# Counting edges with step columns of the sources and one comparison for a group's targets

**Profile.** How to read it: one execution, slowest core, us unless ns; L and a number is a source line. 1 busy time by engine, 2 the same in 40 slices (tenths; PEclk the granted TensorE clock), 3 DMA queues, 4 the chain that set the end, 5 groups by cost and what they waited for, 6 DMA issues and landing times. The chain is left out here.

```text
span 909.2 us, 13301 instructions
## 1 busy us (share of the span) xinstructions
PE 758.6 (83%) x4016; PEld 556.3 (61%) x4039; DVE 481.9 (53%) x1302; ACT 275.6 (30%) x575; POOL 120.4 (13%) x123
## 2 busy tenths in 40 slices
PE   4767879998999899989999899777788468869990
PEld 3333336686678667865768799646445234668880
DVE  5888884245433543351162222368969985523345
ACT  1466544514351435123022122101036440112320
POOL 4000001010101010105024000260000000500004
PEclk9999999999999999999999999988889778989995
DMA  9900001000300030003126525330002000196612
GB/s 348 371 13 0 0 1 47 0 1 1 139 1 1 0 140 1 1 1 138 40 88 220 197 110 200 110 129 1 0 1 93 0 1 1 58 336 220 221 35 86
DMA packets 31155, 76.20 MB, mean 84 GB/s; under 512 B 2938, under 2 KB 21507, under 8 KB 27139
## 3 DMA queue, kind: packets, MB, share of 16 engines
q1 hardware_dynamic: 29186, 70.34, 21.5%
q0 software_dynamic: 1920, 5.25, 1.8%
HBM read 60.52 MB, written 15.06 MB: 83 GB/s over the span
## 5 line engine op out<-in xcount | busy, mean ns | idle before, releaser
L1393 PE MATMUL mps<-q_T,ff_w 128*128 128x128 f32 x800 | 99.4, 282 | 9.5 <-issue 9.4
L1393 PEld LDWEIGHTS mps<-q_T,ff_w 128*128 128x128 f32 x800 | 96.9, 197 | 15.4 <-issue 14.4
L1712 PE MATMUL gps<-ff_w,att_T 128*128 128x256 f32 x400 | 92.7, 381 | 0.1
L1393 PE MATMUL mps<-normed_T,ff_w 128*128 128x512 f32 (+1 forms) x288 | 82.9, 443 | 2.7 <-DVE normed_T L837 2.7
L1393 PE MATMUL mps<-ff_w,arena 128*128 128x256 f32 x360 | 79.0, 381 | 4.3 <-ACT arena L570 4.3
L1712 PEld LDWEIGHTS gps<-ff_w,att_T 128*128 128x128 f32 x400 | 73.4, 191 | 9.0 <-ACT att_T L737 0.5
L1393 PEld LDWEIGHTS mps<-ff_w,arena 128*128 128x128 f32 x360 | 68.2, 190 | 14.2 <-ACT arena L570 5.4
L1471 PE MATMUL gps<-graph 128*128 128x512 bf16 (+1 forms) x342 | 63.9, 318 | 14.6 <-DVE graph L907 9.4
L1171 DVE TENSOR_SCALAR att_T<-mps,moe_b 128x128 f32<-128x128 f32 x100 | 32.5, 348 | 74.3 <-PE mps L1393 74.3
L1393 PEld LDWEIGHTS mps<-normed_T,ff_w 128*128 128x128 f32 x288 | 44.8, 193 | 39.8 <-issue 36.2
L737 ACT ACTIVATE att_T<-mps,moe_b 128x128 f32<-128x128 f32 x100 | 33.3, 365 | 110.7 <-PE mps L1393 110.7
(11 more groups left out here) (343 smaller groups left out, 1194.9 us busy)
## 6 DMA issues: line engine op xcount, KB each, us to landing
ff_w<-in_moe_w SPq DMA_DIRECT2D x16, 1024.0 KB, 7.0
ff_w<-in_moe_w SPq DMA_DIRECT2D x32, 512.0 KB, 5.6
ff_w<-in_ff_w SPq DMA_DIRECT2D x8, 1024.0 KB, 11.9
expert_out<-arena SPq DMA_DIRECT2D x36, 128.0 KB, 1.7
mix_w<-in_mix_w SPq DMA_DIRECT2D x4, 1024.0 KB, 4.9
expert_in<-arena SPq DMA_DIRECT2D x1, 3456.0 KB, 25.8
expert_out<-arena SPq DMA_DIRECT2D x1, 3456.0 KB, 30.3
graph<-expert_in SPq DMA_DIRECT2D x1, 2432.0 KB, 10.8
```

What stands on the lines that cost most here:

```text
L1393: ins = pe.matmul(out[:, c:c + w], lhsT, rhs[:, c:c + w], start=(n == 0), stop=(n == len(pairs) - 1))
L1712: ins = pe.matmul(gps[:, 512:512 + D], hid_chunk[:, j, :], wd[:, j, :], start=(j == 0), stop=(j == J - 1))
```

**Old kernel.**

- median of 3 runs: 911.03 us (910.99 to 914.13)
- profiled execution: its time / its span: 910.98 us / 909.2 us
- busy in the span: TensorE, VectorE, ScalarE: 758.6, 481.9, 275.6 us
- the counting's matmuls (L1471): first at 26.0 us, last at 130.4 us
- VectorE, sources (L907): 176 of mean 381 ns, 59.9 us in all
- VectorE, targets (L905): 88 of mean 252 ns, 22.2 us in all
- ScalarE, squares (L593) and relu (L602): 88 of 394 ns and 88 of 387 ns in the first 150 us
- granted TensorE clock by 10 us from 50 us on: 0.83, 1.00, 0.89, 0.94, 0.83, 1.00, 0.83, 1.00

**Task.**

```python
src = randint(key2, (20000,), 0, 625); dst = randint(key3, (20000,), 0, 625)
o = argsort(dst, stable=True); src, dst = src[o], dst[o]

def gat_layer(x, src, dst, W, a_s, a_d, b):      # three of these
    h = x @ W
    e = leaky_relu((h @ a_s)[src] + (h @ a_d)[dst], 0.2)
    m = segment_max(e, dst, 625)
    p = exp(e - m[dst])
    coef = p / (segment_sum(p, dst, 625)[dst] + 1e-16)
    return segment_sum(coef[:, None] * h[src], dst, 625) + b
# _L1_gnn_ref does the same per head with W_u, W_v on the same src, dst
```

**Change tried.**

`hot_src` no longer holds a one-hot row per edge but a step: VectorE writes 2 where the index is at most the source (a comparison and a multiplication in one instruction) for the even columns, and ScalarE writes sign(src + 0.5 - index), so +1 or -1, for the odd ones, each 128x640. The difference of neighbouring entries is then twice the one-hot row in both cases. `hot_dst` is written for all four columns of a group by one VectorE comparison over 128x4x128 with both inputs broadcast; it has two halves of four slots, so it may run a group ahead of TensorE, which picks the half by a register. At the end of a block ScalarE copies PSUM to `row1` and so frees it, VectorE subtracts neighbours from there, and takes `no_edge` from the result. The factor 2 is taken out when ScalarE copies the turned counts. The number of matmuls, groups and blocks stays the same. (In the diff the declaration of the semaphores, which loses `squared` and gains `counted`, is left out.)

```diff
         count_room = flat(count_src)[0:EP]
         at_least = count_room[:, 0:NT * ET // 2].bitcast(BF16).rearrange("p (b t) -> p b t", b=NT)
-        hot_src, hot_dst = (count_room[:, c:c + EG * n // 2].bitcast(BF16).rearrange("p (s n) -> p s n", s=EG)
-                            for c, n in ((NT * ET, NP), (NT * ET + EG * NP // 2, P)))
+        hot_src = count_room[:, NT * ET:NT * ET + EG * NP // 2].bitcast(BF16).rearrange("p (s n) -> p s n", s=EG)
+        hot_dst = count_room[:, NT * ET + EG * NP // 2:NT * ET + EG * (NP // 2 + P)].bitcast(BF16).rearrange("p (s n) -> p s n", n=P)
         unused = [k_exp[:, 0, 0:N], k_exp[:, 1, 0:N], q_T[:, 0, 0:N], q_T[:, 1, 0:N], row1[:, 0:N]]
-        squares = count_room[:, NT * ET + EG * (NP + P) // 2:][:, 0:P].bitcast(BF16).rearrange("p (u n) -> p u n", u=2)
-        minus_dst = count_room[:, NT * ET + EG * (NP + P) // 2 + P:][:, 0:ET]
+        above_src = count_room[:, NT * ET + EG * (NP // 2 + P):][:, 0:ET]
         gat_pre = prob[:, 0:KD, :]
         xn_tok = gat_out[:, :, 0:D]
         zero_x = prob2[:, 0, 0:D]
...
             act.activation(gat_in[:, 1, :], gps[:, 0:NP], ACT.Copy).then_inc(S["normT_act"], 2)
             turn_no = act.alloc_register("act_hot_turn")
-            pair_no = act.alloc_register("act_hot_pair")
-            act.reg_mov(turn_no, 0)
-            act.reg_mov(pair_no, 0)
+            act.reg_mov(turn_no, 1)
             def count_block(b):
...
                 with act.Fori(first, last) as g:
                     for u in range(2):
                         c = bass.ds(g * EG + 2 * u + 1, 1)
-                        act.activation(squares[:, u, :], iota[0:EP, P * b:P * (b + 1)], ACT.Square, bias=minus_dst[:, c])\
-                            .then_inc(S["squared"], 1)
-                    for u in range(2):
                         act.reg_add(turn_no, turn_no, 2)
-                        act.reg_add(pair_no, pair_no, 1)
-                        free, now = act.snap(turn_no), act.snap(pair_no)
-                        act.wait_ge(S["hot_free"], free)
-                        act.wait_ge(S["squared"], now)
-                        act.activation(hot_dst[:, 2 * u + 1, :], squares[:, u, :], ACT.Relu, scale=-1.0, bias=ones[0:EP, 0:1])\
+                        act.wait_ge(S["hot_free"], act.snap(turn_no))
+                        act.activation(hot_src[:, 2 * u + 1, :], iota[0:EP, :], ACT.Sign, scale=-1.0, bias=above_src[:, c])\
                             .then_inc(S["hot_act"], 1)
-                    act.wait_ge(S["hot_act"], now)
+                act.wait_ge(S["count_filled"], b + 1)
+                if b:
+                    act.wait_ge(S["counted"], b)
+                act.activation(row1[:], gps[:, 0:NP], ACT.Copy).then_inc(S["count_kept"], 1)
             def counts_turned():
                 for l in range(NT):
                     act.wait_ge(S["countT_filled"], l + 1)
-                    act.activation(count_src[:, l, :], count_bank(l), ACT.Copy).then_inc(S["countT_kept"], 1)
+                    act.activation(count_src[:, l, :], count_bank(l), ACT.Copy, scale=0.5).then_inc(S["countT_kept"], 1)
             def gat_rows(l):
                 for i in range(NT):
...
             link(dve.tensor_copy(edge_f[:], edge_i[:]))
             for b in range(NT):
                 dve.tensor_scalar(at_least[:, b, :], edge_f[:, 1, :], float(P * b), None, ALU.is_ge).then_inc(S["at_least_ready"], 1)
-            dve.tensor_scalar(minus_dst, edge_f[:, 1, :], -1.0, None, ALU.mult)
+            dve.tensor_scalar(above_src, edge_f[:, 0, :], 0.5, None, ALU.add)
+            dve.memset(count_dst[:, :, NP - 1:NP], 0.0)
             def normalise_first(dst, r, n):
...
             turn_no = dve.alloc_register("dve_hot_turn")
             dve.reg_mov(turn_no, 0)
+            half_no = dve.alloc_register("dve_hot_half")
+            dve.reg_mov(half_no, 0)
             def count_block(b):
                 first = dve.value_load(span_i[0:1, 0, b:b + 1], min_val=0, max_val=EGN - 1)
                 last = dve.value_load(span_i[0:1, 1, b:b + 1], min_val=1, max_val=EGN)
                 with dve.Fori(first, last) as g:
-                    for s in range(EG):
-                        dve.reg_add(turn_no, turn_no, 1)
+                    dve.reg_alu(half_no, half_no, EG, ALU.bitwise_xor)
+                    half = dve.snap(half_no, min_val=0, max_val=EG)
+                    for s in range(0, EG, 2):
+                        if s == 0:
+                            dve.reg_add(turn_no, turn_no, 1)
+                            dve.wait_ge(S["hot_free"], dve.snap(turn_no))
+                            dve.tensor_tensor(hot_dst[:, bass.ds(half, EG), :],
+                                              iota[0:EP, None, P * b:P * (b + 1)].broadcast_to([EP, EG, P]),
+                                              edge_f[:, 1, bass.ds(g * EG, EG)][:, :, None].broadcast_to([EP, EG, P]), ALU.is_equal)
+                        dve.reg_add(turn_no, turn_no, 1 if s == 0 else 2)
                         dve.wait_ge(S["hot_free"], dve.snap(turn_no))
-                        c = bass.ds(g * EG + s, 1)
-                        if s % 2 == 0:
-                            dve.tensor_scalar(hot_dst[:, s, :], iota[0:EP, P * b:P * (b + 1)], edge_f[:, 1, c],
-                                              None, ALU.is_equal)
-                        dve.tensor_scalar(hot_src[:, s, :], iota[0:EP, :], edge_f[:, 0, c], None, ALU.is_equal)\
+                        dve.tensor_scalar(hot_src[:, s, :], iota[0:EP, :], edge_f[:, 0, bass.ds(g * EG + s, 1)], 2.0, ALU.is_le, ALU.mult)\
                            .then_inc(S["hot_ready"], 1)
                 score_weights(b)
-                dve.wait_ge(S["count_filled"], b + 1)
-                dve.tensor_copy(count_dst[:, b, :], gps[:, 0:NP])
-                dve.tensor_scalar(no_edge[:, b, :], gps[:, 0:NP], 0.0, NOEDGE, ALU.is_equal, ALU.mult).then_inc(S["count_kept"], 1)
+                dve.wait_ge(S["count_kept"], b + 1)
+                dve.tensor_tensor(count_dst[:, b, 0:NP - 1], row1[:, 0:NP - 1], row1[:, 1:NP], ALU.subtract).then_inc(S["counted"], 1)
+                dve.wait_ge(S["counted"], b + 1)
+                dve.tensor_scalar(no_edge[:, b, :], count_dst[:, b, :], 0.0, NOEDGE, ALU.is_equal, ALU.mult)
             score_jobs = [(l, n, k) for l in range(GAT) for n in range(2) for k in range(KD)]
...
             for h, b0, b1 in ((0, 0, 3), (1, 3, NT)):
                 ins = pe.matmul(mps[0:1, 512 * h:512 * h + (b1 - b0) * ET], ones_b[:], blocks[:, b0 * ET:b1 * ET], start=True, stop=True)
             ins.then_inc(S["block_counts"], 1)
-            pe.sem_inc(S["hot_free"], EG)
-            turn_no = pe.alloc_register("pe_hot_turn")
+            pe.sem_inc(S["hot_free"], EG + 1)
             pair_no = pe.alloc_register("pe_hot_pair")
-            pe.reg_mov(turn_no, 0)
+            half_no = pe.alloc_register("pe_hot_half")
             pe.reg_mov(pair_no, 0)
+            pe.reg_mov(half_no, 0)
             def count_block(b):
                 first = pe.value_load(span_i[0:1, 0, b:b + 1], min_val=0, max_val=EGN - 1)
...
                 for c, w in ((0, 512), (512, P)):
                     pe.matmul(gps[:, c:c + w], zero_b[:, 0:P], zero_b[:, 0:w], start=True, stop=False, skip_group_check=True)
                 with pe.Fori(first, last) as g:
+                    pe.reg_alu(half_no, half_no, EG, ALU.bitwise_xor)
+                    half = pe.snap(half_no, min_val=0, max_val=EG)
                     for s in range(EG):
-                        pe.reg_add(turn_no, turn_no, 1)
-                        ready = pe.snap(turn_no)
-                        if s % 2:
+                        if s % 2 == 0:
                             pe.reg_add(pair_no, pair_no, 1)
-                            by_act = pe.snap(pair_no)
-                        pe.wait_ge(S["hot_ready"], ready)
-                        if s % 2:
-                            pe.wait_ge(S["hot_act"], by_act)
+                            pe.wait_ge(S["hot_ready"], pe.snap(pair_no))
+                        else:
+                            pe.wait_ge(S["hot_act"], pe.snap(pair_no))
                         for c, w in ((0, 512), (512, P)):
-                            ins = pe.matmul(gps[:, c:c + w], hot_dst[:, s, :], hot_src[:, s, c:c + w],
+                            ins = pe.matmul(gps[:, c:c + w], hot_dst[:, bass.ds(half + s, 1), :][:, 0, :], hot_src[:, s, c:c + w],
                                             start=False, stop=False, skip_group_check=True)
                         ins.then_inc(S["hot_free"], 1)
                 for c, w in ((0, 512), (512, P)):
```

(4 more changed lines are left out.)

**Predicted.** The prediction took the counting loop to bound all engines, VectorE setting the pace before and ScalarE after. From 911.0 us, minus 8 us for faster groups, plus 2.5 us for block ends, it reached 905.5 us, range 897 to 915 us.

**Effect.** Change in run time: +0.4%.

The changed kernel is slower, by a little: 913.99 us as the median of 20 runs (909.97 to 919.48) against 911.07 us for 20 runs of the kernel before (906.25 to 914.36), a ratio of 1.004 (95% interval 1.0021 to 1.0059). In a later set of runs it was at 1.0055 (1.0027 to 1.0083). The profiled execution took 909.97 us, which is the fastest of its 20, so its end flatters the change; the counting stage has to be read by itself.

A forecast was written before the change was run, and what follows sets the result against it.

The forecast's parts named there:

- the 2.5 us of the ends: Block ends: VectorE waits for ScalarE's 0.8 us copy, subtracts and compares; about 0.5 us more each, 2.5 us in five blocks.
- 8 us of gain: Counting loop: of 44 groups, 32 at full clock save 0.25 us each, 8 us in all.
- with waits I expect 1.4 us for a group: Counting loop at full clock: ScalarE becomes slowest at 1.35 us a group, just ahead of TensorE; 1.4 us with waits.
- The work that was taken from VectorE: Counting loop: four comparisons leave VectorE, one 512-element tensor_tensor of at most 0.69 us comes; VectorE then needs 1.2 us a group.
- The parts at half clock: Counting loop behind gaps between blocks: some 12 groups take 2.13 us whoever feeds them, and nothing is gained.
- The strongest way to the other side: TensorE's sequencer: register-addressed weights cost 0.1 us for each of eight matmuls, 0.45 us more a group, kernel at 928 us.

**Why the prediction was wrong.**

**The forecast.** 905.5 us was forecast, by a faster counting loop; the kernel got 0.4% slower (0.2 to 0.6%). The main cause is that a group of four edge columns still takes 1.67 us at full clock (1.65 us before, 1.40 us forecast), so nothing pays for what the change adds: 0.54 us at the end of each of five blocks, 2.7 us in all, and a later first column in a block, 2.4 and 1.8 us over the five blocks in the two traces of the changed kernel. (With the targets written by two comparisons into fixed slots, so that neither the wide comparison nor the choice of a half stands ahead of the first column, this was within 0.2 us of the kernel before, and the whole kernel was at 1.0011 of it, 0.9991 to 1.0031.) The forecast had the 2.5 us of the ends, nothing for the openings, and 8 us of gain that didn't come.

**The step that failed: "with waits I expect 1.4 us for a group."** It took each engine's work by itself and the slowest of them as the pace. Two things were missing. First, the sign's size: an activation of 640 elements took 0.82 us, and 0.73 to 0.74 us from start to start where ScalarE didn't wait, so 1.48 us for two and not 1.35 (the forecast took 0.78 and 0.68 us from an activation of 625 elements that has a per-partition bias too). The copy of the same size at a block's end, which has no such bias, took 0.70 us. The Trainium skill, in "ScalarE: Activation LUTs", section "What ACT_TABLE_LOAD costs", gives about 280 ns plus 0.833 ns an element where the bias is a pointer operand, and 186 ns plus the same for immediates. An estimate by it is 0.81 us for the sign and 0.72 us for the copy, and the trace agrees to 0.02 us. Second, and larger with 0.19 us a group, the loop between the engines: ScalarE may write a slot only when TensorE has freed it, there are four slots, and TensorE's own turn of the loop got longer.

How the 1.67 us comes about can be followed in single starts of the changed kernel. ScalarE begins the first sign of a group at 63.47 us and the second at 64.20 us, which ends at 65.02 us. TensorE's fourth column waits for it (its weight load starts at 65.17 us). From its last weight load of a group to the first of the next TensorE needs some 0.77 us (63.54 to 64.29 us, 65.18 to 65.96 us), where before the change it was 0.48 us (62.31 to 62.79 us), part of it a wait for VectorE. The register and branch steps of its sequencer take 0.44 us of the 0.77, the largest of them these:

```profile
L1461 PEldq COMPARE_BRANCH  x44: 83/215/247, 28.5 to 135.3; - x44
...
L1463 PEldq FUSED_REGOPS  x44: 87/88/108, 27.2 to 134.0; - x44
...
L1471 PEldq FUSED_REGOPS  x176: 60/64/74, 27.5 to 135.1; - x176
```

(Each row gives the shortest, median and longest step in ns; the branch is 215 ns before the change too, the choice of the half, 88 ns, and the address steps, 64 ns, are new in this form; four steps of 94 ns a group that the kernel before had there are gone.) Then come one column of 0.27 us and the second, whose slot the next sign waits for. That cycle is 3.3 us long and spans two groups. Three runs bear it out. With signs over half the columns the group took 1.58 us, with TensorE's weights at a fixed address 1.51 us (1.60 us in two of the five blocks), and with one column of targets compared in place of four it stayed at 1.68 us. So the pace is set by ScalarE's long signs and TensorE's register steps together, through the four slots; that more slots would free it was not tried. The forecast looked for the gain in VectorE's work; the length of VectorE's comparison no longer mattered to the pace.

**The work that was taken from VectorE.** It was sized right. The comparison of four columns takes 0.69 us and VectorE's busy time fell by 15.1 us. As the group before was paced by VectorE and the group after by the other two, nearly all of that turned into waiting. In one place it didn't: in block 1 the last groups at full clock took 1.85 us before the change (33.45 to 35.31 us; VectorE waited 0.22 us for TensorE in each) and 1.67 us after, some 0.7 us won in four groups. The forecast took 1.65 us for the pace of every block; why block 1 was slower stays open.

**The parts at half clock gain nothing.** The forecast took 2.13 us for such a group, whoever feeds it. They lose: block 2, with the same mean clock of 0.92, took 21.90 us and not 20.62. Its first two groups, the first at half clock and the second in part, took 4.19 us (56.76 to 60.95 us) and not 3.65 (54.20 to 57.85 us). And its first column comes 0.81 us later after the block's opening (TensorE waits 4.69 us for it and not 3.88), as the comparison of four columns stands ahead of the first source step: VectorE needs 0.99 us from the start of the comparison to the end of that step, and needed 0.55 us before. The remaining 0.4 us isn't accounted for. Not every block begins at half clock either: block 4 had full clock throughout, before and after, and went from 14.35 to 15.24 us, 0.6 us of it at its opening.

**The end of a block.** 0.5 us more each was forecast, 2.5 us in all. With VectorE reading PSUM itself again TensorE's wait at the last block's end fell from 2.58 to 2.04 us, three of the four gaps between blocks by 0.53 to 0.55 us, and the wait in the fourth from 2.96 to 2.42 us: 2.7 us in all. This step was right.

**The strongest way to the other side** was TensorE's register-addressed weights, put at 928 us by an extra 0.1 us for each of eight matmuls, which would make a group 0.45 us longer. The mechanism is there, its size was too large: the group with fixed weights is 0.07 to 0.16 us shorter.

**The traces and the times.** In the first pair of traces the changed kernel loses 7.1 us up to the attention scores. Of them 1.2 us stand ahead of the counting, where the same 12 warming matmuls took 5.06 us and not 3.83 (4.45 to 5.12 us in the other kernels' traces), and 1.5 us are the 20 matmuls behind the last block, partly at half clock. The remaining 4.4 us are the blocks, 4.0 us, and the end of the last one, 0.5 us; they are near the 0.4% of the timed runs, 3.6 us. The profiled execution then ends 1.0 us before that of the kernel before, as the half-clock stretches behind 500 us fell otherwise; a second trace of the same kernel ended 8.4 us after it. Both traces of the changed kernel have the half clock behind the last block (6.12 and 6.27 us for the 20 matmuls), and the one of the kernel before hasn't (4.58 us). Whether that comes with the change stays open: there is one trace of the latter.

**What to carry to other kernels.**

Work that three engines pass on through a ring of slots need not be paced by the busiest of them: add up the cycle from one slot's release to the next (producer's whole duration, the consumer's turn of its loop, the signal), divide by the groups it spans, and compare that with each engine's own sum. An address in a register on the consumer lets one producer run ahead, and here it lengthened the cycle that the other producer stood in. When a loop is entered several times, count what stands ahead of its first turn as well. And when a wait moves from one engine to another, ask what else was a reading away from being the limit; here the new limit stood 0.02 us from the old one.

**What the runs showed of the hardware.**

- A loop's closing branch on TensorE's weight queue took 215 ns at the median (83 to 247), on VectorE 56 ns and on ScalarE 45 ns. The Trainium skill, "Advanced Engine Details and Errata", section "Control Flow Timing", gives about 108 ns for a compare-and-branch; here the measured times decide, and they differ by engine.
- The releaser that the profile names can be the wrong one. TensorE's idle time was put down to VectorE's source step (15.9 us), yet with VectorE's comparison cut from 0.69 to 0.29 us the group didn't move. In the changed kernel that source step ended at 63.93 us, and TensorE's sequencer reached the step that waits for it only at 64.18 us.
- A merged row can hide short waits: signs shown as one row without idle time stood 0.73 us apart within a group and 0.91 to 0.96 us from group to group.
- The same program ended at 908.2 us with a mean granted clock of 0.944 and at 917.6 us with 0.930. In its 20 runs the three at 0.944 and 0.945 took 910.0 to 910.6 us, and the eight at 0.930 to 0.936 took 916.6 to 919.5 us. A single trace's end can't carry a verdict of half a per cent here.
